# A state-space block's output stretch, reordered: seeded banks, state product by row groups, residual by half-batches

### What is the reference?

```python
h = layernorm(x) * (1 + ca) + sa
# state-space layer, 256 inner channels, 16 states
xz = layernorm(h, gamma, beta) @ W_in.T
x_part, z = split(xz, 2)
x_conv = silu(causal_conv4(x_part))
state = state @ A.T + u_t @ Bm.T            # scan over the tokens
out   = (x_conv + state @ Cm) * sigmoid(z)
x = x + ga * (h + out @ W_out.T)
# second layer-norm and the router
h2 = layernorm(x) * (1 + cb) + sb
router_logits = silu(h2 @ router_w1) @ router_w2
# softmax, top 32 tokens for each expert and batch, expert FFN, combine
x = x + gb * ffn(h2)
```

### What was edited?

- The silu of the convolution no longer stands in SBUF: ScalarE writes it (`seed`) into four banks, one for each quarter of a batch's tokens, and the state product accumulates onto it (`start=False`). VectorE's separate addition goes away; its gate product reads the bank.
- The state product uses only the 32 rows of `c_block` that are not zero for a quarter, with the two quarters of a half-batch in turn; the number of products stays 8 for a half-batch.
- The projection has two banks, the transposes and the router's product one each (two each before).
- GpSimd makes the residual base by half-batches, from the time the state is ready, two ahead of the half-batch whose power it computes. Its constants come before that.
- The negated mean and the variance plus epsilon of the third layer-norm are computed on VectorE (before: on GpSimd).
- ScalarE's and TensorE's loops have the steps of different half-batches one or two apart, up to the end of the loop.

```diff
--- before.py
+++ after.py
@@ -259,8 +259,11 @@
         tr_bank = bank[0:2]
         xz_bank = bank[2:6]
         y_bank, small_bank = bank[6], bank[7]
-        sc_bank, out_bank, tr3_bank, router_bank = bank[2:4], bank[4], (bank[0], bank[7]), (bank[1], bank[6])
+        QC = 2 * CH
+        sc_bank, out_bank, tr3_bank, router_bank = bank[2:6], bank[6:8], bank[0], bank[1]
         logit_bank, other_bank = bank[5], bank[6]
+        y_pair = y[:, :, :, :].rearrange("p a m t -> p a (m t)").rearrange(
+            "p a (q m t) -> p a q m t", q=2, m=M)
         ptr_bank, slot_bank, ffn_bank, eout_bank = bank[0], (bank[1], bank[7]), bank[1:4], bank[4]
         ptr_first = (bank[0], bank[4], bank[5], bank[6])
         scatter_bank = bank[5:8] + bank[1:4] + [bank[0], bank[4]]
@@ -410,12 +413,11 @@
                     pool.tensor_tensor(hs[:, b, tiles], hs[:, b, tiles], per_row(shift_a, b, HALF), ALU.add
                                        ).then_inc(h_ready, 1)
 
-            def base(b):
-
-                pool.wait_ge(xn_ready, 2 * (b + 1))
-                pool.wait_ge(gates_ready, 1)
-                order.after(pool.tensor_tensor(hs[:, b], hs[:, b], per_row(gates, b, STEPS), ALU.mult))
-                pool.tensor_tensor(hs[:, b], hs[:, b], xs[:, b], ALU.add).then_inc(base_ready, 1)
+            def base(n):
+
+                b, tiles = n // 2, slice((n % 2) * HALF, (n % 2 + 1) * HALF)
+                order.after(pool.tensor_tensor(hs[:, b, tiles], hs[:, b, tiles], per_row(gates, b, HALF), ALU.mult))
+                pool.tensor_tensor(hs[:, b, tiles], hs[:, b, tiles], xs[:, b, tiles], ALU.add).then_inc(base_ready, 1)
 
             modulated(0)
             power(0, 1, 0, STEPS, FIRST_VAR[1])
@@ -429,20 +431,6 @@
                     power(0, 3, 0, STEPS, FIRST_VAR[3])
                 if b + 1 < B:
                     modulated(b + 1)
-            for b in range(B):
-                base(b)
-            def third_power(n):
-
-                b, j0 = n // 2, (n % 2) * HALF
-                pool.wait_ge(moments_ready, B + n)
-                pool.tensor_scalar(neg_mean[:, 2, b, j0:j0 + HALF], mean_var[:, j0:j0 + HALF, 0], -1.0, None, ALU.mult)
-                order.after(pool.tensor_scalar(var[:, 2, b, j0:j0 + HALF], mean_var[:, j0:j0 + HALF, 1], LN_EPS, None,
-                                               ALU.add))
-                power(2, b, j0, HALF)
-
-            third_power(0)
-            third_power(1)
-
             pool.wait_ge(xz_mm, 8 * B)
             pool.iota(token_of[:, :, :], pattern=[[1, STEPS], [STEPS, CH]], base=0, channel_multiplier=0,
                       allow_small_or_imprecise_dtypes=True).then_inc(const_ready, 1)
@@ -453,9 +441,22 @@
             pool.affine_select(out=next_half[:, :], in_=next_half[:, :], compare_op=ALU.not_equal,
                                fill=1.0, base=-E, pattern=[[-1, P]], channel_multiplier=1
                                ).then_inc(const_ready, 1)
-            for n in range(2, UNITS):
+
+            def third_power(n):
+
+                b, j0 = n // 2, (n % 2) * HALF
+                pool.wait_ge(moments_ready, B + n)
+                power(2, b, j0, HALF)
+
+            pool.wait_ge(xn_ready, 2 * B)
+            pool.wait_ge(gates_ready, 1)
+            pool.wait_ge(state_ready, 1)
+            base(0)
+            base(1)
+            for n in range(UNITS):
                 third_power(n)
-
+                if n + 2 < UNITS:
+                    base(n + 2)
 
             pool.wait_ge(slots_ready, 1)
             pool.wait_ge(stored[0], 16 * B)
@@ -500,9 +501,16 @@
                     act.activation(xn_t[:, b % 2, hf * HALF:(hf + 1) * HALF, :], tr_bank[hf][:, :],
                                    ACT.Identity, scale=gamma, bias=beta).then_inc(xnt_ready, 1)
 
-            def silu_conv(b, m):
-                act.wait_ge(conv_done, 2 * b + m + 1)
-                act.activation(conv[:, m, b], conv[:, m, b], ACT.Silu).then_inc(silu_done, 1)
+            def seed(n):
+
+                b, hf = n // 2, n % 2
+                act.wait_ge(conv_done, 2 * (b + 1))
+                for i in range(2):
+                    q = 2 * hf + i
+                    if b > 0:
+                        act.wait_ge(y_ready, 2 * (n - 2) + i + 1)
+                    act.activation(sc_bank[q][:, :].rearrange("p (m t) -> p m t", m=M),
+                                   conv[:, :, b, q * QC:(q + 1) * QC], ACT.Silu).then_inc(silu_done, 1)
 
             def power_step(r, k):
 
@@ -584,12 +592,10 @@
                             "p (r t) -> p r t", r=2), ACT.Copy).then_inc(pow_ready, 1)
                     if b + 1 < B and k == 1:
                         transposed(b + 1)
-                    if b == B - 1:
-                        silu_conv(k // M, k % M)
-
-            for b in range(2, B):
-                for m in range(M):
-                    silu_conv(b, m)
+
+            act.wait_ge(xz_read, 8 * B)
+            seed(0)
+            seed(1)
 
             def third_norm(k):
 
@@ -606,33 +612,28 @@
                 act.wait_ge(tr3_done, k + 1)
                 if k >= 2:
                     act.wait_ge(router_mm, k - 1)
-                act.activation(h2_t[:, hf, :], tr3_bank[hf][:, :], ACT.Identity, scale=mod_b[:, 1, b:b + 1],
+                act.activation(h2_t[:, hf, :], tr3_bank[:, :], ACT.Identity, scale=mod_b[:, 1, b:b + 1],
                                bias=mod_b[:, 0, b:b + 1]).then_inc(h2_ready, 1)
 
             def router_silu(k):
                 b, hf = k // 2, k % 2
                 act.wait_ge(router_mm, k + 1)
-                act.wait_ge(base_ready, B)
+                act.wait_ge(base_ready, 2 * (b + 1))
                 in_token_order = routed[:, b].rearrange("p (c j) -> p j c", j=STEPS)
                 act.activation(in_token_order[:, hf * HALF:(hf + 1) * HALF, :],
-                               router_bank[hf][:, :].rearrange("p (j c) -> p j c", c=CH), ACT.Silu
+                               router_bank[:, :].rearrange("p (j c) -> p j c", c=CH), ACT.Silu
                                ).then_inc(routed_ready, 1)
 
 
-            for n in range(1, UNITS):
+            for n in range(1, UNITS + 4):
+                if n + 1 < UNITS:
+                    seed(n + 1)
+                if 0 <= n - 2 < UNITS:
+                    third_norm(n - 2)
+                if 0 <= n - 3 < UNITS:
+                    second_modulation(n - 3)
                 if n >= 4:
                     router_silu(n - 4)
...
             act.wait_ge(max_ready, 1)
             act.wait_ge(index_ready, 1)
@@ -859,59 +860,60 @@
             def normalised(k):
 
                 pe.wait_ge(xhat3_ready, k + 1)
-                if k >= 2:
-                    pe.wait_ge(h2_ready, k - 1)
+                if k >= 1:
+                    pe.wait_ge(h2_ready, k)
                 for j in range(HALF):
-                    ins = pe.transpose(tr3_bank[k % 2][:, j * P:(j + 1) * P], xhat3[:, k % 2, j, :], ident[:, :])
+                    ins = pe.transpose(tr3_bank[:, j * P:(j + 1) * P], xhat3[:, k % 2, j, :], ident[:, :])
                 ins.then_inc(tr3_done, 1)
 
             def router(k):
 
                 pe.wait_ge(h2_ready, k + 1)
                 pe.wait_ge(in_r1, 16)
-                if k >= 2:
-                    pe.wait_ge(routed_ready, k - 1)
-                pe.matmul(router_bank[k % 2][:, :], r1[:, :], h2_t[:, k % 2, :], start=True, stop=True
+                if k >= 1:
+                    pe.wait_ge(routed_ready, k)
+                pe.matmul(router_bank[:, :], r1[:, :], h2_t[:, k % 2, :], start=True, stop=True
                           ).then_inc(router_mm, 1)
 
-            for n in range(UNITS + 1):
+            def states_out(n):
+
+                b, hf = n // 2, n % 2
+                if n == 0:
+                    pe.wait_ge(state_ready, 1)
+                pe.wait_ge(silu_done, 2 * (n + 1))
+                for k in range(2):
+                    for m in range(M):
+                        for i in range(2):
+                            q = 2 * hf + i
+                            rows = slice(32 * q, 32 * (q + 1))
+                            ins = pe.matmul(sc_bank[q][:, m * QC + k * CH:m * QC + (k + 1) * CH],
+                                            c_block[rows, 2 * q + k, m * P:(m + 1) * P], y1[rows, b, :],
+                                            start=False, stop=True, skip_group_check=True)
+                ins.then_inc(sc_mm, 1)
+
+            def project(k1):
+
+                b = k1 // 2
+                pe.wait_ge(y_ready, 2 * (k1 + 1))
+                pe.wait_ge(wout_ready, B)
+                if k1 >= 2:
+                    pe.wait_ge(x1_ready, k1 - 1)
+                for k in range(HALF):
+                    for m in range(M):
+                        ins = pe.matmul(out_bank[k1 % 2][:, k * D:(k + 1) * D],
+                                        y_pair[:, k1 % 2, k // 2, m, (k % 2) * CH:(k % 2 + 1) * CH],
```

(86 more changed lines are left out.)

### What did one profiled run look like?

One profiled execution on the slowest core, in us unless ns is written; L12 is line 12 of the kernel. 1 busy time (PEld: TensorE's weight loads), 2 busy tenths in 40 slices (PEclk: granted clock), 3 DMA queues, 4 the chain that ended last, 5 costly groups with the idle time before them and its releaser, 6 DMA issues.

```text
span 232.3 us, 4093 instructions
## 1 busy us (share of the span) xinstructions
PE 168.7 (73%) x1430; PEld 123.6 (53%) x1430; DVE 169.8 (73%) x407; ACT 111.0 (48%) x243; POOL 118.9 (51%) x135
## 2 busy tenths in 40 slices
PE   0961794980699984048899999765038599999995
PEld 0630451520454661024799988520024599999994
DVE  4999986985986899996899999712969556341062
ACT  2564496990475952104705667783332164553200
POOL 4589479979255069990036563510037775323300
PEclk9997699997589996555999999979656889999999
DMA  5979300000000000000001121120001636600054
GB/s 173 375 188 257 111 1 0 3 0 1 0 0 1 3 0 0 0 0 0 3 0 45 52 88 47 52 84 3 0 11 45 181 104 185 204 3 4 3 196 168
DMA packets 12196, 15.04 MB, mean 65 GB/s; under 512 B 2193, under 2 KB 9105, under 8 KB 12177
## 3 DMA queue, kind: packets, MB, share of 16 engines
q1 hardware_dynamic: 11664, 13.75, 18.3%
q0 software_dynamic: 512, 1.05, 2.0%
HBM read 10.59 MB, written 4.19 MB: 64 GB/s over the span
## 4 chain that ended last, share of the span: by engine, by line
DVE 35%; PE 33%; POOL 18%; issue 6%; DMA 4%; ACT 2%; SPq 1%; POOLq 0%; ACTq 0%; DVEq 0%
PE bank L981 9%; DVE xn L1070 6%; PE bank L1000 6%; DVE wout_g L1154 5%; POOL rstd L364 5%; DVE conv L1087 4%; DVE st L1054 4%; PE bank L966 3%; POOL gate_z L464 3%; PE bank L874 3%; PE bank L887 2%; PE bank L903 2%; DMA xs<-in_x 2%; POOL hs L410 2%; DMA gate_z<-norm_rows,slot_row 2%
## 5 line engine op out<-in xcount | busy, mean ns | idle before, releaser
L1087 DVE SCALAR_TENSOR_TENSOR conv<-u,vec,conv 128x1024 f32<-128x1024 f32 x24 | 38.6, 1610 | 2.2 <-ACT conv L565 1.7
L464 POOL DMA_INDIRECT gate_z<-norm_rows,slot_row x16 | 17.3, 1081 | 24.4 <-DVE slot_row L1267 19.8
L364 POOL TENSOR_TENSOR rstd<-var,minus_half 128x8 f32<-128x8 f32 (+1 forms) x16 | 22.1, 1383 | 7.9 <-DVE var L1062 7.0
L1070 DVE TENSOR_SCALAR xn<-hs,neg_mean,rstd 128x128 f32<-128x128 f32 x32 | 17.7, 624 | 7.5 <-POOL rstd L364 7.5
L981 PE MATMUL bank<-gate_z,conv 128*128 128x128 bf16 x384 | 21.9, 219 | 0.0
L981 PEld LDWEIGHTS bank<-gate_z,conv 128*128 128x128 bf16 x384 | 21.6, 98 | 0.2 <-issue 0.2
L482 ACT ACTIVATE xhat<-hs,neg_shift,rstd 128x128 f32<-128x128 f32 x32 | 13.2, 482 | 17.3 <-POOL neg_shift L367 17.3
L830 PE MATMUL bank<-xn_t,win_t 128*128 128x512 f32 x32 | 19.2, 710 | 0.2 <-ACT conv L565 0.2
L802 PE MATMUL bank<-xn_t,win_t 128*128 128x512 f32 x32 | 18.7, 690 | 0.0
L788 PE MATMUL bank<-ident,xn 128*128 128x128 f32 x32 | 6.8, 360 | 16.1 <-DVE xn L1070 16.1
L577 ACT ACTIVATE gate_z<-bank 128x512 f32<-128x512 f32 x16 | 9.2, 596 | 19.5 <-PE bank L830 19.5
(11 more groups left out here) (203 smaller groups left out, 392.1 us busy)
## 6 DMA issues: line engine op xcount, KB each, us to landing
experts<-in_w SPq DMA_DIRECT2D x48, 128.0 KB, 3.0
norm_rows<-xhat SPq DMA_DIRECT2D x8, 256.0 KB, 2.0
out<-hs SPq DMA_DIRECT2D x7, 256.0 KB, 2.5
xs<-in_x SPq DMA_DIRECT2D x3, 512.0 KB, 5.8
xs<-in_x SPq DMA_DIRECT2D x2, 256.0 KB, 3.6
y<-in_w_mod SPq DMA_DIRECT2D x1, 384.0 KB, 4.2
win_t<-in_w_in_t SPq DMA_DIRECT2D x1, 256.0 KB, 6.0
gate_z<-norm_rows,slot_row POOLq DMA_INDIRECT x16, 2.6
```

The costliest lines, as they stand in the source:

```text
L364: ins = pool.tensor_tensor(r, var[:, kind, b, j0:j0 + n], minus_half[:, 0:n], ALU.pow)
L464: pool.indirect_dma_start(out=picked[:, t // B, t % B, :], out_offset=None, in_=norm_rows, in_offset=bass.IndirectOffsetOnAxis(ap=slot_row ...
L1070: ins = dve.tensor_scalar(xn[:, j, :], hs[:, b, j, :], neg_mean[:, 1, b, j:j + 1], rstd[:, 1, b, j:j + 1], ALU.add, ALU.mult)
L1087: dve.scalar_tensor_tensor(out=acc, in0=u[:, m, HALO - s:HALO - s + STEPS, :], scalar=conv_w[:, CONV_TAPS * (m + 1) - 1 - s:CONV_TAPS * (m ...
```

### What were the times without the change?

| | before |
|---|---|
| Time, median of 3 runs | 237.34 us (236.13 to 237.86) |
| The profiled execution's own time | 234.17 us |
| Span of its core in the profile | 232.3 us |
| Busy: TensorE products / VectorE / ScalarE / GpSimd | 168.7 / 169.8 / 111.0 / 118.9 us |
| State ready (last carry addition ends) | 111.28 us |
| Two successive state products of the output stretch begin | 135.60 and 140.47 us |
| Last projection ends / logits begin | 147.14 / 159.04 us |

### Did it help?

Run time went down by 9.3%.

The kernel takes 215.21 us (median of 4 runs, 213.31 to 216.93) against 236.74 us (4 runs, 234.59 to 237.86): a ratio of 0.907, 95% interval 0.897 to 0.918. Ratio and interval leave out runs in a slower state. The profiled executions took 234.17 and 215.42 us, with spans of 232.3 and 213.6 us, so the traces have 18.7 us to account for. The other 2.8 us between the medians lie within the spread of the runs (the kernel before ranged from 232.26 to 237.86 us over all its runs) and are not seen in any trace.

A forecast was written before the change was run, and what follows sets the result against it. VectorE's carry steps were taken to bound the scan, TensorE the output stretch before and ScalarE after the change. Gains of 14 + 2.4 - 1 = about 15.4 us gave 222 us, range 217 to 228.

The forecast's parts named there:

- 14 us in the scan: Scan up to the state: holding GpSimd's base back until the state is ready gains 14 of 16.5 us.
- 2.4 us in the output stretch: Output stretch: half-batches of about 4.55 us, set by ScalarE, instead of 4.87 save 8 x 0.3 = 2.4 us.
- 1 us for the first base: Output stretch: the first base, now ahead of the first residual, takes back part of the saving, 1 us in the sum.
- nothing at the end: After the output stretch: the tail hardly moves.
- six gated weights: VectorE's scan: six gated weights fall from 9.80 to 1.5 us, at an estimated 0.25 us each, 8.3 less.
- The step that failed: Scan: of 16.5 us less on VectorE only 14 count, because TensorE's own products and projections begin to bind.
- two taps: VectorE's scan: two convolution taps fall from 6.75 to 2.5 us, 4.2 less, once GpSimd's base is held back.
- the third tap: VectorE's scan: the third tap and the last two gated weights, slowed the same way, give about 4 us more.
- half-batches of 4.55 us, set by ScalarE: Output stretch: ScalarE gains the silu, 1.05 us, and binds at about 4.55 us a half-batch, instead of TensorE's 4.87.
- the 4.2 us forecast for it: Output stretch: GpSimd's work in a half-batch comes to 4.2 us with the base of about 2.5 us.
- not to 0.9: Output stretch: the state product falls from 1.79 us towards 0.9 if the two row groups run side by side.
- The rival of the forecast: Output stretch: the base shuts VectorE out, 7.4 instead of 4.87 us a half-batch, about 242 us; chance of slower 0.03.

### Why the prediction missed

The forecast was 222 us (217 to 228): a gain of 15.4 us, made up of 14 us in the scan, 2.4 us in the output stretch less 1 us for the first base, and nothing at the end. Direction and cause were right. The time, 215.21 us, lies 1.8 us below the range.

**The main cause of the gain** is that GpSimd no longer builds the residual base beside VectorE's scan. There, VectorE's operations with two inputs in SBUF had to take turns with GpSimd's: with the base late and by half-batches, and nothing else changed, the kernel before needs 13.57 us from the first copy of the scan to the state instead of 31.36, the same as with the whole change (13.56), and takes 222.44 us. That it is the two inputs in SBUF which hold the gated weights up was shown by moving one of them to PSUM while GpSimd worked: six weights took 1.26 us instead of 5.48. The Trainium skill, "SBUF — State Buffer", section "Who interferes with whom", says that a VectorE instruction with two SBUF inputs contends with a GpSimd instruction that reads SBUF. The run just told agrees with it.

**How much it cost was set by the length of GpSimd's operations.** Cut from 1024 to 512 columns, in the old place and with nothing else changed, the same base left the scan at 22.48 us (one run) instead of 31.36, and the six gated weights at 5.49 instead of 9.80; a weight that was held up lasted about as long as one operation of GpSimd both times (2.35 to 2.43 beside 2.38 to 2.47 us, 1.28 to 1.35 beside 1.31 to 1.39). So of the 17.8 us, about 8.9 come from the shorter operations and 8.9 from moving them away, counted in that order. The same section of the Trainium skill says of VectorE's two-port modes that whoever issues first keeps the shared ports for the whole instruction and the other fully blocks; the two lengths of operation here agree with that also for two inputs.

**The step that failed: "of these 16.5 us I count 14, because TensorE's own products and projections begin to bind".** VectorE's terms were sized well: two taps 4.15 us less (4.2 forecast), six gated weights 8.51 (8.3), the third tap 3.23 - 1.26 = 1.97 and two more weights 2.55 - 0.49 = 2.06 (4 for both), together 16.7. (The forecast's 0.25 us for a gated weight does not follow from the tap's cost per column, which gives 0.16; it is 1.29 / 6 = 0.22.) But TensorE took nothing back; the scan lost 17.8 us, 1.1 more than VectorE's operations. VectorE's longer waits for TensorE's products were 0.77 and 1.26 us before and 0.58 and 0.24 after, 1.2 less. Before, TensorE idled up to 7.29 us at a time and had a mean granted clock of 0.67 there; after, it was kept busy 12.59 of 13.61 us at 1.00, and the carry product took 1.06 us instead of 1.88, a projection 1.12 instead of 2.08. The 0.67 stood in the trace's windows and was not used: a stretch that loses its idle time can also gain clock. Instead of 2.5 us lost, about 1.1 were won; with 0.2 more from VectorE's operations that makes 17.8 us against 14.

**The output stretch was about right in sum, by other parts.** Forecast were half-batches of 4.55 us, set by ScalarE, instead of 4.87, and 1 us more for the first base: 1.4 us less; measured 35.85 to 33.60 us, 2.25 less. The 4.87 us were read from the last half-batches. Before, GpSimd's powers, one for each half-batch, began 4.29 to 4.38 us apart for most of the stretch, with VectorE busy 17.1 of 17.4 us there (eight times 4.87 would be 39 us for a stretch of 35.85), so 4.55 us would have gained nothing. In the changed kernel ScalarE did not bind: it was busy 24.3 of 33.6 us, the least of the four engines. The first seven powers began 4.04 to 4.06 us apart, with GpSimd busy for 3.76 us of that (power 1.02, shift 0.20, base 1.28 + 1.26), against the 4.2 us forecast for it; TensorE's waits for ScalarE's seeds were 0.98 us for the first and 0.76 for a later one. The first base delayed nothing: it ended at 97.30 us, and the first residual addition at 99.97 us waited for the first projection. That projection took 3.46 us, later ones 2.05, with a granted clock of 0.73 from the state to 100.00 us. The state product fell to 1.09 us, not to 0.9.

**The rest of the change keeps the output stretch from paying for the move.** Put on the kernel before, the late base alone stretched the way from the state to the last projection from 35.85 to 40.42 us, with GpSimd at 5.21 us a half-batch; the whole change has 33.60 and is about 7 us faster (215.21 against 222.44). It takes the two small steps ahead of the power, negated mean and variance plus epsilon (1.11 us a half-batch there), from GpSimd and leaves VectorE's gate product one input in SBUF; how much each part of it gives was not tested. The rival of the forecast, base and VectorE taking turns at 7.4 us a half-batch, did not come about even with the late base alone (5.21). With the base beside the scan by halves, the rest shortens the same way from 38.60 to 33.24 us, but little of it reached the time: 226.89 us against a single run of 228.08 without it. In the two traces the work behind that stretch took 89.58 us with the rest of the change and 85.04 without, at a lower granted clock (0.67 and 0.83 before and behind the logits, against 0.86 and 0.88); why the clock was lower is open.

**The end hardly moved:** from the last projection to the logits it is 11.91 us before and 12.17 after.

**Part of the miss is spread.** The gain of 18.7 us in the traces, taken from the 237.34 us that the forecast started from, gives 218.6 us, inside the range. The measured median lies another 3.4 us lower: 2.8 us by which the medians differ more than the traces, and 0.6 because the kernel before has a median of 236.74 us over four runs. With only one of the two, this spread or the scan's missing 3.8 us, the time would have stayed inside the range.

### What carries over to other kernels?

Where GpSimd and VectorE work beside each other, look for VectorE operations with two inputs in SBUF that take several times their usual time, and move GpSimd's work, put one input in PSUM, or at least cut GpSimd's operations short. Before moving work out of a stretch, read the granted clock of that stretch: here, where TensorE's idle time went, the clock came back as well. Look at what stands beside the moved work in its new place too: here the move alone lengthened the stretch that it went to by 4.6 us. And read the time of a step from all its repetitions, not from the last two.

### What did the runs show of the hardware beyond that?

A tiny VectorE operation with one input in SBUF was held up as well. Timeline of VectorE and GpSimd in the changed kernel, from one half-batch:

```profile
109.00 1.26 POOL L420 TENSOR_TENSOR hs<-hs,xs 128x512 f32<-128x512 f32 x1
109.04 0.38 DVE L1221 BATCH_NORM_AGGREGATE mean_var<-st 128x2 f32<-128x6 f32 x4
...
109.45 0.83 DVE L1223 TENSOR_SCALAR neg_mean<-mean_var 128x4 f32<-128x4 f32 x1
...
110.20 0.16 DVE L1224 TENSOR_SCALAR var<-mean_var 128x4 f32<-128x4 f32 x1
110.27 1.27 DVE L1205 SCALAR_TENSOR_TENSOR y<-gate_z,bank 128x512 f32<-128x512 f32 x2
...
110.44 1.02 POOL L367 TENSOR_TENSOR rstd<-var,minus_half 128x4 f32<-128x4 f32 x1 [0.18 <-DVE var L1224]
```

The negation of four columns takes 0.83 us and ends just as GpSimd's addition does (109.00 + 1.26 = 110.26), while the moments beside it run at their usual pace. With the base early by halves, when GpSimd is free in that place, all eight of these negations took 0.17 us. So the number of inputs in SBUF alone does not tell which VectorE operations are held up; what sets the negation apart from the moments was not tested. Each such wait ties VectorE to the end of GpSimd's addition, in half-batches that come 4.05 us apart. GpSimd pays too: with the base beside the scan, its operation of 512 columns took 2.25 us next to a convolution tap instead of 1.27.
